# A graph-attention kernel: two more broadcast rows from three exact bf16 parts, with new instruction orders

**Trace summary.** How to read it: one execution, slowest core, us unless ns; L and a number is a source line. 1 busy time by engine, 2 the same in 40 slices (tenths; PEclk the granted TensorE clock), 3 DMA queues, 4 the chain that set the end, 5 groups by cost and what they waited for, 6 DMA issues and landing times.

```text
span 949.0 us, 17110 instructions
## 1 busy us (share of the span) xinstructions
PE 885.2 (93%) x5873; PEld 746.4 (79%) x5873; DVE 783.5 (83%) x2170; ACT 741.6 (78%) x1474; POOL 470.4 (50%) x445
## 2 busy tenths in 40 slices
PE   1688989999999999999999999999999999989974
PEld 1456878897978888897888889797888889778863
DVE  4568977998889889888989989888989988788852
ACT  2457978797979889797987889797987879778751
POOL 2016463574656545454745555464654545554611
PEclk9989989999999999999999999999999999999997
DMA  8121001010111111110111111011111000000010
GB/s 248 45 80 55 24 1 45 23 46 3 47 42 45 45 46 46 46 45 2 45 45 46 45 45 46 4 48 41 45 45 45 2 23 2 22 24 1 2 44 23
DMA packets 28677, 37.40 MB, mean 39 GB/s; under 512 B 944, under 2 KB 20016, under 8 KB 28592
## 3 DMA queue, kind: packets, MB, share of 16 engines
q1 hardware_dynamic: 28592, 36.31, 12.0%
HBM read 27.92 MB, written 8.39 MB: 38 GB/s over the span
## 4 chain that ended last, share of the span: by engine, by line
PE 87%; ACT 5%; DVE 3%; DMA 2%; issue 1%; POOL 1%; SPq 0%; ACTq 0%; POOLq 0%; DVEq 0%
PE bank L405 22%; PE bank L309 12%; PE bank L430 12%; PE bank L441 12%; PE bank L350 11%; PE bank L323 6%; PE bank L264 5%; PE bank L417 3%; PE bank L253 1%; PE bank L292 1%; PE bank L334 1%; DVE logit L1576 1%; ACT attn L1051 1%; ACT logit L1100 1%; DMA adj_t<-in_adj_dram 1%
## 5 line engine op out<-in xcount | busy, mean ns | idle before, releaser
L834 POOL TENSOR_TENSOR logit<-logit,mask 128x1024 f32<-128x1024 f32 x160 | 347.7, 2185 | 126.2 <-ACT logit L1100 126.2
L1100 ACT ACTIVATE logit<-bank,xl 128x512 f32<-128x512 f32 x320 | 201.2, 704 | 85.4 <-PE bank L264 85.4
L405 PEld LDWEIGHTS bank<-xl,logit 128*128 128x128 f32 x2048 | 243.9, 192 | 10.8 <-issue 6.2
L405 PE MATMUL bank<-xl,logit 128*128 128x129 f32 x2048 | 250.6, 276 | 0.1
L1564 DVE CUSTOM_DVE_ANT_0 junk<-bank,mask_T 128x512 bf16<-128x512 f32 x320 | 201.7, 686 | 22.1 <-PE bank L264 22.1
L1576 DVE TENSOR_TENSOR logit<-logit,bank 128x1024 f32<-128x1024 f32 x160 | 191.0, 1208 | 6.7 <-PE bank L253 4.4
L350 PE MATMUL bank<-w_t,x1T 128*128 128x258 f32 (+1 forms) x512 | 137.7, 395 | 3.7 <-ACT x1T L1090 3.7
L441 PE MATMUL bank<-xl,logit 128*128 128x257 f32 x512 | 124.0, 387 | 3.6 <-ACT logit L1143 3.6
L309 PE MATMUL bank<-attn,xs 128*128 128x512 f32 x256 | 120.9, 616 | 6.7 <-ACT xs L1060 6.7
L430 PE MATMUL bank<-w_t,hid_T 128*128 128x259 f32 x512 | 124.4, 386 | 0.8 <-ACT hid_T L1170 0.8
L441 PEld LDWEIGHTS bank<-xl,logit 128*128 128x128 f32 x512 | 93.9, 193 | 15.4 <-ACT logit L1143 4.0
(11 more groups left out here) (113 smaller groups left out, 1256.8 us busy)
## 6 DMA issues: line engine op xcount, KB each, us to landing
adj_t<-in_adj_dram SPq DMA_DIRECT2D x16, 1024.0 KB, 5.2
x_t<-in_x_dram SPq DMA_DIRECT2D x16, 512.0 KB, 4.2
out_dram<-out_t SPq DMA_DIRECT2D x16, 512.0 KB, 5.0
w_t<-in_L_gnn_W_dram SPq DMA_DIRECT2D x3, 256.0 KB, 6.3
w_t<-in_L_gnn_W_dram SPq DMA_DIRECT2D x1, 512.0 KB, 5.9
hid_T<-in_L_gnn_a_dram SPq DMA_DIRECT2D x1, 256.0 KB, 5.5
hid_T<-in_L_gnn_att_src_dram SPq DMA_DIRECT2D x1, 256.0 KB, 6.4
hid_T<-in_L_gnn_att_dst_dram SPq DMA_DIRECT2D x1, 256.0 KB, 6.5
```

The source lines that it names most:

```text
L405: last = nc.tensor.matmul(u.bank[:, j * D1:(j + 1) * D1], logit[n][:, k, q * P:(q + 1) * P], xl1[g % 2][:, k, n * D1:(n + 1) * D1], start= ...
L834: nc.gpsimd.tensor_tensor(logit[n][:, b, :], logit[n][:, b, :], mask[g % 4][:, b, :], ALU.add).then_inc(masked_ready[layer], 1)
L1100: last = nc.scalar.activation(logit[n][:, b, :], u.bank[:], ACT.Prelu, bias=a_col(g, n, b), alpha=SLOPE)
```

**Old kernel.**

| | before |
|---|---|
| median of 3 runs | 951.34 us |
| the profiled execution: its own time, its span | 950.77 us, 949.0 us |
| TensorE (PE) busy | 885.2 us, 93% |
| VectorE (DVE), ScalarE (ACT), GpSimd (POOL) busy | 783.5, 741.6, 470.4 us |
| mean granted TensorE clock | 0.983 |
| PE busy in the stretches 0 to 40, 40 to 80, 80 to 120 us | 15.29, 30.12, 38.97 us |
| PE busy in 400 to 460, 460 to 520, 520 to 580 us | 60.00, 60.00, 60.00 us |
| PE busy in 850 to 900, 900 to 950 us | 47.46, 30.35 us |
| last graph, layer 2 scores: first cut on POOL, first spreading matmul | 919.82, 920.97 us |
| last graph, layer 2 shift: ready on ACT, its four float32 transposes | 925.27 us, 925.33 us for 1.11 us |

**Task.**

```python
def _L0_gnn_ref(h, W, a, adj):
    Wh = h @ W
    s_i, s_j = Wh @ a[:F_out, 0], Wh @ a[F_out:, 0]
    e = leaky(s_i[:, :, None] + s_j[:, None, :])
    attention = softmax(where(adj > 0, e, -9e15), axis=1)
    return leaky(einsum('bij,bjf->bif', attention, Wh))
def gat_layer(x, mask, W, a_src, a_dst, bias, concat):   # 4 heads of 128, then 1 head of 256
    xl = (x @ W).reshape(B, N, H, F)
    asrc, adst = einsum('bnhf,hf->bnh', xl, a_src), einsum('bnhf,hf->bnh', xl, a_dst)
    e = leaky_relu(asrc[:, :, None, :] + adst[:, None, :, :], 0.2)
    attn = softmax(where(mask[..., None], e, -1e9), axis=1)
    return einsum('bsdh,bshf->bdhf', attn, xl) + bias
x = layernorm(x + _L0_gnn_ref(x, W0, a0, adj))
mask = (adj > 0) | eye
x = layernorm(x + gat_layer(elu(gat_layer(x, mask, layer 1)), mask, layer 2))
```

**Patch.** Both rows now go the way of the others. `dot_x` writes the layer 0 score into a zeroed tile `s_tile`; GpSimd cuts it (`cut_s`), TensorE turns it (`turn_s`), ScalarE copies it (`s_parts_out`) and `s_row` is four bf16 matmuls. The layer 2 shift does the same by `cut_c`, `c_parts` and `c_parts_out` with a tile of its own. For each graph that is 8 float32 transposes fewer, and 8 bf16 matmuls, 2 turns, 2 ScalarE copies and 4 small GpSimd operations more, and two uses more of the ring. VectorE waits for two more constants before its first `dot_x`. The opening, step and closing lists of all four engines are written anew; the step is rotated, so that at step t most stages run for a graph one lower than before and the layer 0 masks and scores two lower, and the weight products `through_w1` and `through_w2` on VectorE stand at other places in the opening.

```diff
-        c_part_rows = [sb(f"c_part_rows{i}", [P, P], BF16) for i in range(LAST_BATCH)]
+        c_part_rows = [sb(f"c_part_rows{i}", [P, P], BF16) for i in range(LAST_BATCH + 1)]
+        s_part_rows = sb("s_part_rows", [P, P], BF16)
...
+            def turn_s(g):
+                if not live(g):
+                    return
+                pe.wait_ge(s_parts_ready, nth(1, g, 0))
+                part_rows_of(take("s_parts", g), s_tile)
+
             def s_row(g):
                 if not live(g):
                     return
-                ring.emptied(pe, "wa0", g)
-                spread(take("s_row", g), [s[g % 2][:, 0, b:b + 1] for b in range(NB)])
+                ring.emptied(pe, "s_parts", g)
+                spread_parts(take("s_row", g), pick_last, 0, 1, s_part_rows)
...
-                if n == LAST:
-                    pe.wait_ge(shift_ready[1], nth(1, g, 0))
-                    spread(take("c_row", g, n), [shift[LAST_BATCH][:, 0, 0, b:b + 1] for b in range(NB)])
                     return
                 k = batch_of(n)
                 ring.emptied(pe, "c_parts", g, k)
-                spread_parts(take("c_row", g, n), pick_c, n % BATCH * NB, 1, c_part_rows[k])
+                if n == LAST:
+                    spread_parts(take("c_row", g, n), pick_last, 0, 1, c_part_rows[k])
+                else:
+                    spread_parts(take("c_row", g, n), pick_c, n % BATCH * NB, 1, c_part_rows[k])
...
+            def cut_s(g):
+                if not live(g):
+                    return
+                ring.emptied(pool, "wa0", g)
+                cut_parts(s_parts[:, 0, :], [s_parts[:, i, :] for i in range(PARTS)], s_parts_ready)
...
+            def s_parts_out(g):
+                if not live(g):
+                    return
+                u = ring.full_for(act, "s_parts", g)
+                nc.scalar.copy(s_part_rows[:], u.bank[:].bitcast(BF16)[:, 0:P]).then_inc(u.free, 1)
...
                 dot_x(0)
                 mask_T_high(0)
                 masked0(0)
-                through_w1()
                 neg_shift_0(0)
-                through_w2()
+                dot_x(1)
                 rden_0(0)
                 make_mask(1)
-                dot_x(1)
+                mask_T_high(1)
+                masked0(1)
+                through_w2()
+                neg_shift_0(1)
                 make_mask(2)
-                mask_T_high(1)
                 gathered0(0)
-                masked0(1)
+                rden_0(1)
+                through_w1()
```

More of the change, by code:

```diff
@@ L116, in build @@
         junk = sb("junk", [P, NB, N], BF16)
-        s = [sb(f"s{i}", [P, 2, NB]) for i in range(2)]
+        s = [sb(f"s{i}", [P, NB]) for i in range(2)]
         attn0 = [sb(f"attn0_{i}", [P, NB, N]) for i in range(2)]
@@ L139, in build @@
         joint = sb("joint", [P, H + 1, NB])
-        c_tile = [sb(f"c_tile{i}", [P, P]) for i in range(LAST_BATCH)]
-        shift = [t[:, 0:PARTS * BATCH * NB].rearrange("p (s n b) -> p s n b", s=PARTS, n=BATCH) for t in c_tile]
-        shift.append(sb("last_shift", [P, 1, 1, NB])[:])
+        c_tile = [sb(f"c_tile{i}", [P, P]) for i in range(LAST_BATCH + 1)]
+        shift = [c_tile[k][:, 0:PARTS * n * NB].rearrange("p (s n b) -> p s n b", s=PARTS, n=n)
+                 for k, n in enumerate([BATCH] * LAST_BATCH + [1])]
+        s_tile = sb("s_tile", [P, P])
+        s_parts = s_tile[:, 0:PARTS * NB].rearrange("p (s b) -> p s b", s=PARTS)
         score_tile = [sb(f"score_tile{i}", [P, P]) for i in (1, 2)]
@@ L480, in opening @@
                 ab_parts(0, 0)
-                b_row(0, 0)
                 a_row(0, 0)
-                b_row(0, 1)
                 a_row(0, 1)
                 xl1_half(1, 0, 0)
-                b_row(0, 2)
[L487 to L490, removed]
-                b_row(0, 3)
[L492 to L507, removed]
+                b_row(0, 0)
+                a_row(0, 2)
+                b_row(0, 1)
+                xl1_half(1, 0, 1)
+                xl1_half(1, 1, 0)
+                xl1_half(1, 1, 1)
+                a_row(0, 3)
+                xl1_half(1, 2, 0)
+                gather0(2, 0)
+                xl1_half(1, 2, 1)
+                b_row(0, 2)
+                c_parts(0, 0)
+                c_row(0, 0)
+                xl1_half(1, 3, 0)
+                xl1_half(1, 3, 1)
+                c_row(0, 1)
+                wa0_rows(3)
+                c_row(0, 2)
+                b_row(0, 3)
+                head(0, 0, 0)
                 c_row(0, 3)
-                head(0, 0, 0)
                 head(0, 0, 1)
@@ L635, in closing @@
-            def closing():
+            def step(t):
+                a_row(t - 4, 0)
+                mask_rows(t - 2, 0)
+                b_row(t - 4, 0)
+                a_row(t - 4, 1)
+                gather0(t - 3, 1)
+                head(t - 5, 3, 0)
+                a_row(t - 4, 2)
+                mask_rows(t - 2, 1)
+                turn_s(t - 2)
+                head(t - 5, 3, 1)
+                b_row(t - 4, 1)
+                s_row(t - 2)
+                a_row(t - 4, 3)
+                product2(t - 6, 0)
+                hidden0(t - 3, 0)
+                hid_rows(t - 5, 0)
+                hidden0(t - 3, 1)
+                product2(t - 6, 1)
+                hid_rows(t - 5, 1)
+                product2(t - 6, 2)
+                hid_rows(t - 5, 2)
+                c_parts(t - 4, 0)
+                b_row(t - 4, 2)
+                hid_rows(t - 5, 3)
+                product2(t - 6, 3)
+                c_row(t - 4, 0)
+                xl2_block(t - 5, 0)
+                b_row(t - 4, 3)
+                c_row(t - 4, 1)
+                xl2_block(t - 5, 1)
+                x1_rows(t - 3, 0)
+                xl2_block(t - 5, 2)
+                x1_rows(t - 3, 1)
+                xl2_block(t - 5, 3)
+                xl1_half(t - 3, 0, 0)
+                head(t - 4, 0, 0)
+                xl1_half(t - 3, 0, 1)
+                ab_parts(t - 5, 1)
+                c_row(t - 4, 2)
+                xl1_half(t - 3, 1, 0)
+                b_row(t - 5, LAST)
+                a_row(t - 5, LAST)
+                xl1_half(t - 3, 1, 1)
+                head(t - 4, 0, 1)
+                xl1_half(t - 3, 2, 0)
+                head(t - 4, 1, 0)
+                xl1_half(t - 3, 2, 1)
+                c_row(t - 4, 3)
+                head(t - 4, 1, 1)
+                wa0_rows(t - 1)
+                xl1_half(t - 3, 3, 0)
+                c_parts(t - 5, LAST_BATCH)
+                head(t - 4, 2, 0)
+                xl1_half(t - 3, 3, 1)
+                gather0(t - 2, 0)
+                c_row(t - 5, LAST)
+                ab_parts(t - 3, 0)
+                head(t - 4, 2, 1)
@@ new lines, in closing @@
+            def closing():
+                a_row(13, 0)
+                mask_rows(15, 0)
+                a_row(13, 1)
+                b_row(13, 0)
+                gather0(14, 1)
+                turn_s(15)
+                head(12, 3, 0)
+                a_row(13, 2)
+                mask_rows(15, 1)
+                b_row(13, 1)
+                head(12, 3, 1)
+                s_row(15)
+                hidden0(14, 0)
+                hid_rows(12, 0)
+                hidden0(14, 1)
+                hid_rows(12, 1)
+                a_row(13, 3)
+                product2(11, 0)
+                b_row(13, 2)
+                b_row(13, 3)
+                product2(11, 1)
+                product2(11, 2)
+                hid_rows(12, 2)
+                hid_rows(12, 3)
+                product2(11, 3)
+                xl2_block(12, 0)
+                c_parts(13, 0)
+                xl2_block(12, 1)
+                x1_rows(14, 0)
+                xl2_block(12, 2)
+                c_row(13, 0)
+                x1_rows(14, 1)
+                xl2_block(12, 3)
+                c_row(13, 1)
+                xl1_half(14, 0, 0)
+                c_row(13, 2)
+                xl1_half(14, 0, 1)
+                head(13, 0, 0)
+                ab_parts(12, 1)
+                head(13, 0, 1)
+                b_row(12, LAST)
+                head(13, 1, 0)
+                a_row(12, LAST)
+                xl1_half(14, 1, 0)
+                xl1_half(14, 1, 1)
+                c_row(13, 3)
+                xl1_half(14, 2, 0)
+                head(13, 1, 1)
+                xl1_half(14, 2, 1)
+                gather0(15, 0)
+                c_parts(12, LAST_BATCH)
+                xl1_half(14, 3, 0)
+                head(13, 2, 0)
+                xl1_half(14, 3, 1)
+                c_row(12, LAST)
+                head(13, 2, 1)
+                hid_rows(13, 0)
+                ab_parts(14, 0)
+                head(13, 3, 0)
+                a_row(14, 0)
+                b_row(14, 0)
+                a_row(14, 1)
+                b_row(14, 1)
+                gather0(15, 1)
@@ L664, in closing @@
[L664 to L670 removed]
+                head(14, 1, 0)
+                xl1_half(15, 2, 0)
+                head(14, 1, 1)
```

(278 more changed lines are left out.)

796 lines of the change are left out of this document (236 added, 560 removed).

**Estimate beforehand.** TensorE was taken to bound the repeated steps, busy 60.00 of 60 us. The sum 951.3 - 4.8 (steps) - 2 (opening) + 0.5 (end) gave 945.0 us; 944.5 us was predicted, range 938.5 to 949.5.

**After the run.** Run time stayed within half a per cent, down by 0.25%.

Over 12 runs of each the kernel after takes 947.84 us (947.41 to 951.08) against 951.19 us (949.95 to 953.25) for the kernel before, a ratio of 0.9975 with a 95% interval of 0.9963 to 0.9987. On another occasion, with 10 runs of the change and 19 of the kernel before on one chip, it was 949.73 against 950.54 us, 0.9987 (0.9976 to 0.9998). So the change makes the kernel faster by 0.1 to 0.3%, 0.8 and 3.4 us by the two pairs of medians; 6.8 us were forecast (951.34 to 944.5).

A forecast was written before the change was run, and what follows sets the result against it.

The forecast's parts named there:

- That TensorE bounds the steps and each replaced row saves 0.15 us: In the repeated steps, TensorE busy 60.00 of 60 us; 32 replaced rows at 0.15 us each save 4.8 us.
- That the first aggregation comes 2 to 3 us earlier and 2 us of it last: In the opening, layer 1 weight products move behind the first exponential; aggregation 2 to 3 us earlier, 2 us kept.
- the longer way of the first score row: In the opening, the first score row's longer way costs about 1.2 us against the earlier first aggregation.
- That the end costs only 0.5 us more: In the tail, the last shift row's added pieces, less a shorter spread, make the end 0.5 us longer.
- the last shift row: In the tail, its cut, turn and copy add 1.15 us; a shorter spread returns about 0.6 us.
- The rival named in the prediction: Longer chains or extra ring turns block TensorE 0.7 us in each of 16 graphs: 955 us; chance of slower 0.07.

**Why the prediction was wrong.**

The forecast was a sum of three terms on 951.3 us: 4.8 us less for the steps, 2 us less for the opening, 0.5 us more for the end. That gives 945.0 us; the time predicted was 944.5 us, and nothing in it accounts for the half microsecond between them. The measured 947.84 us lies in the stated range of 938.5 to 949.5, but the gain is about half of the forecast one, and 0.8 us on the second occasion. In what follows, TensorE's work is the sum of its pieces, each at its start-to-start length in the steps, and the rest of its time is time without work: waits, and what the lower clock costs. The opening ends where the fifth graph's aggregation begins, the closing is the time without work behind that.

**That TensorE bounds the steps and each replaced row saves 0.15 us: right, a little high.** The step went from 54.18 to 53.85 us, but with the new lists and no parts it is 54.11 us, so the two rows save 0.26 us and not 0.30. In all 5.2 us of work left TensorE, 4.3 of them by the rows (4.8 forecast). ScalarE and GpSimd took the copies and cuts without a wait in the steps.

**That the first aggregation comes 2 to 3 us earlier and 2 us of it last: wrong on the way, and the total came out by luck.** The weight products did leave the way of the first exponential, which came 1.0 and 1.5 us earlier (23.57 and 23.04 instead of 24.56 us). With the lists alone it began at 21.70 us, so the longer way of the first score row cost 1.3 to 1.9 us (1.2 forecast). But the first aggregation began at 30.21 and 29.68 us instead of 29.70, no earlier: its input was there at 28.44 instead of 29.44 us, but the new list puts 2.2 us of the second graph's work ahead of it, from 27.99 us on. The gain is at the second graph's aggregation (45.87 instead of 51.69 us), which the forecast did not name. Up to the fifth graph's aggregation two profiled executions of the change had 2.3 and 5.9 us less time without work.

**That the end costs only 0.5 us more: this is the step that failed.** It priced one chain, the last shift row, and left the rest of the closing as it was, though its lists were written anew. The chain was priced nearly right: from the last graph's turned layer 2 scores to its first layer 2 product it took 9.64 us before (920.40 to 930.04) and 10.34 us after (919.19 to 929.53), 0.7 us more. The timeline of PE at the end, kernel before and then after:

```profile
925.33 1.11 PE L253 MATMUL bank<-ident,last_shift 128*128 128x128 f32 x4 [3.74 <-ACT last_shift L1109]
930.04 9.13 PE L441 MATMUL bank<-xl,logit 128*128 128x257 f32 x32 [3.60 <-ACT logit L1143]
```

```profile
924.67 0.29 PE L262 MATMUL bank<-ident_b,c_tile 128*128 128x128 bf16 x1 [4.29 <-POOL c_tile L869]
925.32 0.61 PE L268 MATMUL bank<-c_part_rows,pick_last 128*128 128x128 bf16 x4 [0.36 <-ACT c_part_rows L1172]
929.53 10.08 PE L450 MATMUL bank<-xl,logit 128*128 128x257 f32 x32 [3.60 <-ACT logit L1183]
```

The waits are 4.29 and 0.36 us instead of 3.74, and the shorter spread (0.61 instead of 1.11 us) gives part of that back. But the closing as a whole has 7.8 and 9.6 us more time without work in the two executions of the change (26.9 and 28.7 against 19.1). The forecast had no term for that: it put the rewritten order of the closing at nothing.

**The main cause of the measured outcome is the new closing,** which takes back the 7.0 us that the new opening wins. This is shown with both rows spread by float32 transposes again and only the lists new: that kernel takes 949.79 us against 950.54 before and 949.73 for the whole change beside it. Its opening has 7.0 us less time without work than the kernel before (46.2 against 53.2) and its closing 7.0 us more (26.1 against 19.1). The largest piece is TensorE's time without work between the last graph's turned layer 1 scores and its first layer 1 head: 9.0 us instead of 3.1. With either list it takes 27 to 29 us from the last graph's turned scores to its first head; the list of before laid 23.9 us of TensorE work there, the new one 19.6. The two kernels' lists show why: before those scores are turned, the new one does three and a half of the four heads of graph 14 (the last but one, counted from 0), the old one two. VectorE also begins the last graph's maxima later, 6.2 us after the turn (863.67 us) instead of 2.5, but it ends them 17.6 instead of 17.0 us after it, so that order matters little. With the order of before put back for the last 100 us, the kernel without the parts has 3.2 us without work there instead of 9.0. Its whole closing fell only from 26.1 to 24.5 us, as the stretch ahead now has 4.3 us instead of 0.1. It took 947.62 us against 950.82, and 949.79 against 950.54 with the new closing: about 2 us, on two occasions whose intervals meet (0.9946 to 0.9979 and 0.9979 to 1.0000). The change with its parts took 947.75 us against 950.57 with that order, 0.9972, no clear gain over its own 0.9975 and 0.9987.

**The second loss is the parts' own.** On top of the new lists they take 4.3 us of work off TensorE (866.0 to 861.7) and give back 1.1 us in the opening and 2.6 us in the closing of one profiled execution, 4.7 and 0.8 us in the other; the medians beside each other are 949.79 without them and 949.73 us with them. With the last 100 us in the old order it is 947.62 without the parts and 947.75 with them. Two places can be named: the 1.3 to 1.9 us ahead of the first exponential and the 0.7 us at the last shift row, both where TensorE has no other work until the row is there. How much of the remainder is the clock's is not shown.

**The rival named in the prediction** was an extra wait from the turns in the ring of banks. In the change it doesn't occur: between 165 and 775 us TensorE has no wait. It is real all the same: with the parts put into the lists of before, one place of a turn made a wait of 1.63 us in every step and 987.95 us in all. With that turn moved the wait was gone and the kernel still took 967.71 us, 8.3 us more up to the fifth graph's aggregation and 8.6 us more in the closing. At the places tried the parts gain nothing without new lists, and new lists come with a new opening and closing, which the forecast did not price.

**What stays open.** The order of before in the last 100 us returns at most about 2 of the 7 us that the new closing costs, by medians, and 1.6 by the split of one execution. Another 3.2 us are without work ahead of the last graph's x1, where the kernel before has 0.1; the first wait there is for graph 14's normed x1 (0.88 us); no run isolates this. The rest can't be told from the clock, which falls at other moments in each execution.

**What to carry to other kernels.**

A software pipeline like this one has three prices: what a step saves, and what the opening and the closing cost, where the bound is a chain and not the engine's work. A change of the lists must be priced in all three; ask above all how much independent work the list leaves beside the last item's longest chain. A form that is cheaper for one engine but has a longer chain (two cuts, a turn and a copy ahead of the spread) paid here only where that engine was saturated, and each further use of a bank ring moves every later one onto another bank.

**What was not expected of the hardware.**

The spread of the change's time goes with TensorE's clock. Two executions of the change, busy time by stretch, the first with 951.08 us and then the second with a span 2.0 us shorter:

```profile
40.00:80.00 40.00, 36.72 (x155) 26.79 (x156) 30.70 (x125) 23.82 (x54) 10.81 (x14) 0.87 0.16 54
80.00:120.00 40.00, 32.77 (x257) 27.58 (x256) 35.90 (x89) 30.34 (x59) 21.45 (x21) 1.00 0.09 27
```

```profile
40.00:80.00 40.00, 35.28 (x167) 24.89 (x167) 31.96 (x127) 24.60 (x56) 12.62 (x18) 1.00 0.17 54
80.00:120.00 40.00, 33.00 (x257) 28.73 (x258) 38.06 (x94) 32.24 (x64) 21.16 (x21) 0.92 0.12 40
```

The first has part of 40 to 80 us at 1.2 GHz (0.87) and none of 80 to 120 us; the second has it the other way round (1.00 and 0.92). Over the change's executions the mean clock goes from 0.978 to 0.983 and the time from about 951.1 to 947.7 us, 0.36%. The clock isn't all of it: the kernel before stays at 0.981 to 0.983 in the 19 runs beside it and still takes 949.10 to 953.24 us, 949.10 to 951.04 at 0.983 and 950.92 to 953.24 at 0.981. The variation is as large as the whole effect looked for. The Trainium skill says in "TensorE: Matmul & The Clock Gate", Part 1, that the ramp to the full clock varies from run to run and costs under 1% of a typical kernel's span. By that page it could be passed over. The trace agrees that the clock varies from run to run and that it costs under 1%, but 0.36% is too much to pass over for changes of 0.3%, and the stretches shown lie 40 us and more behind the start.
